# A recurrence in two groups: order of its parts, a product and a sum in two halves, other places for the tile operations

**Profile.** One profiled execution on the slowest core, in us unless ns is written; L12 is line 12 of the kernel. 1 busy time (PEld: TensorE's weight loads), 2 busy tenths in 40 slices (PEclk: granted clock), 3 DMA queues, 4 the chain that ended last, 5 costly groups with the idle time before them and its releaser, 6 DMA issues. The chain is left out here.

```text
span 8079.8 us, 271556 instructions
## 1 busy us (share of the span) xinstructions
PE 6099.3 (75%) x110960; PEld 5314.3 (66%) x110960; DVE 4380.2 (54%) x8175; ACT 4626.6 (57%) x12582; POOL 4108.8 (51%) x1564
## 2 busy tenths in 40 slices
PE   8988777777677777687776787776566666699999
PEld 6777666666566666676666666665455555588888
DVE  2222466566566666566666666665566556622222
ACT  4444566555565555565555565555676766544444
POOL 0000187676487777387767387776366655400000
PEclk9999898788888888898888888887778777799999
DMA  2222322221322221322221322222201110000000
GB/s 47 41 48 47 104 47 62 61 59 37 97 47 62 63 57 35 104 49 59 59 63 29 105 47 62 55 63 56 95 18 35 40 38 14 12 19 16 19 16 13
DMA packets 778773, 404.05 MB, mean 50 GB/s; under 512 B 687242, under 2 KB 728468, under 8 KB 772116
## 3 DMA queue, kind: packets, MB, share of 16 engines
q1 hardware_dynamic: 777620, 387.35, 20.0%
HBM read 188.07 MB, written 178.19 MB: 45 GB/s over the span
## 5 line engine op out<-in xcount | busy, mean ns | idle before, releaser
L312 DVE TENSOR_REDUCE sums<-prod 128x64 f32<-128x4288 f32 (+31 forms) x640 | 1948.9, 3045 | 533.4 <-issue 280.7
L1557 PE MATMUL ffn_up<-ffn_x2T,ffn_w 128*128 128x256 f32 x3200 | 885.5, 417 | 374.7 <-ACT ffn_hid L1611 373.6
L285 POOL TENSOR_TENSOR prod<-KU,expo 128x3840 f32<-128x3840 f32 x160 | 1147.7, 7173 | 0.0
L285 POOL TENSOR_TENSOR prod<-SA,expo 128x3840 f32<-128x3840 f32 x160 | 1146.8, 7167 | 0.0
L759 PE MATMUL xps<-X,PQ 64*64 64x64 f32 x20480 | 942.6, 240 | 265.4 <-ACT PQ L1127 212.7
L759 PEld LDWEIGHTS xps<-X,PQ 64*64 64x64 f32 x20480 | 828.6, 153 | 364.0 <-issue 363.4
L1611 ACT ACTIVATE ffn_hid<-ffn_up,ffn_b 128x256 f32<-128x256 f32 x1600 | 692.8, 471 | 640.2 <-PE ffn_up L1557 632.0
L270 POOL TENSOR_TENSOR prod<-KU,expo 128x576 f32<-128x576 f32 (+11 forms) x240 | 708.8, 2966 | 529.8 <-ACT expo L374 528.8
L1568 PEld LDWEIGHTS ffn_dn<-ffn_w,ffn_hid 128*128 128x128 f32 x6400 | 905.6, 219 | 84.5 <-ACT ffn_hid L1611 42.9
L786 PE MATMUL ring<-PQ 64*64 64x64 f32 x20480 | 923.2, 232 | 45.3 <-ACT kqT L1112 20.6
L1568 PE MATMUL ffn_dn<-ffn_w,ffn_hid 128*128 128x128 f32 x6400 | 910.5, 303 | 46.2 <-ACT ffn_hid L1611 40.1
(11 more groups left out here) (126 smaller groups left out, 10739.3 us busy)
## 6 DMA issues: line engine op xcount, KB each, us to landing
s_scratch<-level SPq DMA_DIRECT2D x640, 128.0 KB, 2.8
SA<-s_scratch SPq DMA_DIRECT2D x20, 2048.0 KB, 14.2
KU<-s_scratch SPq DMA_DIRECT2D x20, 2048.0 KB, 9.8
rk_scratch<-soft SPq DMA_DIRECT2D x160, 128.0 KB, 2.7
rkrow<-soft SPq DMA_DIRECT2D x80, 256.0 KB, 2.4
u_scratch<-X SPq DMA_DIRECT2D x160, 128.0 KB, 2.7
z_scratch<-zrow SPq DMA_DIRECT2D x160, 128.0 KB, 2.7
h_scratch<-Z SPq DMA_DIRECT2D x80, 256.0 KB, 3.2
```

Of the source, the lines that this page charges most:

```text
L285: pool.tensor_tensor(self.value_columns(g, t, m, D), self.state_of(g, t)[:, m:D, :], self.expo[g][:, m:D].unsqueeze(2).to_broadcast([P, D ...
L312: dve.tensor_reduce(self.sums[g][:, t % 2, :], self.value_columns(g, t, 0, columns(t)).rearrange("p s d -> p d s"), AX_X, ALU.add).then_in ...
L1557: pe.matmul(up[slot][:, 0:T], w1[:, e, f * P:(f + 1) * P], x2T[par][:], start=True, stop=True)\
```

**Old kernel.**

| what | value |
|---|---|
| median of 3 runs | 8094.71 us (8083.46 to 8098.73) |
| profiled execution, its own time | 8081.61 us |
| span of its trace | 8079.8 us |
| PE, PEld | 75%, 66% of the span |
| DVE, ACT, POOL | 54%, 57%, 51% of the span |
| granted TensorE clock, mean | 0.856 |

**Computes.**

```python
def rec_step(carry, inp):            # 64 steps, one after the other, for every (chain, head)
    R, h = carry                     # R is 64 x 64, h has 64 elements
    zt, kt, vt, bt = inp
    qh = jax.nn.softmax(h, axis=-1)
    v_old = jnp.einsum('bhij,bhj->bhi', R, kt)
    R = R + (bt * (vt - v_old))[..., :, None] * kt[..., None, :]
    h = zt + jnp.einsum('bhij,bhj->bhi', R, qh)
    return ((R, h), h)
```

**Patch.**

- `PARTS`: for steps 32 to 63 group 1 comes half a step behind group 0: its state part of step t-1 stands after group 0's key part of step t, and its key part of step t ahead of group 0's state part.
- The big product of a state-form step is two GpSimd instructions, over elements 0 to 31 and 32 to 63 of the result's columns; its sum is two VectorE instructions, and each waits for one half only (the semaphore `uprod_ok` then counts two for such a step).
- The tile operations stand at other fractions among the recurrence's parts on VectorE, ScalarE and GpSimd; the work in them is the same.

```diff
 KEY, SCORE, VALUE, STATE = range(4)
-PARTS = [(kind, t, g) for t in range(S) for kind in (KEY, SCORE, VALUE, STATE) for g in range(2)]
+PARTS = [(kind, t, g) for t in range(STATE_FIRST) for kind in (KEY, SCORE, VALUE, STATE) for g in range(2)]
+for t in range(STATE_FIRST, S):
+    PARTS += [(KEY, t, 0)] + ([(STATE, t - 1, 1)] if t > STATE_FIRST else []) + [(SCORE, t, 0), (VALUE, t, 0),
+                                                                              (KEY, t, 1), (STATE, t, 0),
+                                                                              (SCORE, t, 1), (VALUE, t, 1)]
+PARTS += [(STATE, S - 1, 1)]
...
+HALVES = (slice(0, D // 2), slice(D // 2, D))
+
+
+def products(x, t):
+
+    return (2 * S - STATE_FIRST) * x + t + max(0, t - STATE_FIRST)
...
-        pool.tensor_tensor(self.value_columns(g, t, m, D), self.state_of(g, t)[:, m:D, :],
-                           self.expo[g][:, m:D].unsqueeze(2).to_broadcast([P, D - m, D]), ALU.mult)\
-            .then_inc(self.uprod_ok[g], 1)
+        for half in HALVES:
+            pool.tensor_tensor(self.value_columns(g, t, m, D)[:, :, half], self.state_of(g, t)[:, m:D, half],
+                               self.expo[g][:, m:D].unsqueeze(2).to_broadcast([P, D - m, D // 2]), ALU.mult)\
+                .then_inc(self.uprod_ok[g], 1)
...
-        dve.wait_ge(self.uprod_ok[g], S * x + t + 1)
+        dve.wait_ge(self.uprod_ok[g], products(x, t) + 1)
...
-        dve.tensor_reduce(self.sums[g][:, t % 2, :], self.value_columns(g, t, 0, columns(t)).rearrange("p s d -> p d s"),
-                          AX_X, ALU.add).then_inc(self.sum_ok[g], 1)
+        values = self.value_columns(g, t, 0, columns(t)).rearrange("p s d -> p d s")
+        if state_form(t):
+            dve.tensor_reduce(self.sums[g][:, t % 2, HALVES[0]], values[:, HALVES[0], :], AX_X, ALU.add)
+            dve.wait_ge(self.uprod_ok[g], products(x, t) + 2)
+            dve.tensor_reduce(self.sums[g][:, t % 2, HALVES[1]], values[:, HALVES[1], :], AX_X, ALU.add)\
+                .then_inc(self.sum_ok[g], 1)
+        else:
+            dve.tensor_reduce(self.sums[g][:, t % 2, :], values, AX_X, ALU.add).then_inc(self.sum_ok[g], 1)
...
             def body(i, rest, ln, x, k):
-                recur(x, k, 0.00, 0.49)
+                recur(x, k, 0.000, 0.380)
                 if rest is not None:
                     normalise(rest, 0)
-                recur(x, k, 0.49, 0.53)
+                recur(x, k, 0.380, 0.420)
                 if rest is not None:
                     normalise(rest, 1)
...
```

More of the change, by code:

```diff
@@ L1020, in body @@
             def body(i, rest, ln, x, k):
-                recur(x, k, 0.00, 0.12)
+                recur(x, k, 0.000, 0.100)
                 if rest is not None:
                     rates(rest)
-                recur(x, k, 0.12, 0.14)
+                recur(x, k, 0.100, 0.120)
                 if rest is not None:
                     shift(rest, 0)
-                recur(x, k, 0.14, 0.18)
+                recur(x, k, 0.120, 0.160)
                 if rest is not None:
                     shift(rest, 1)
-                recur(x, k, 0.18, 0.32)
+                recur(x, k, 0.160, 0.260)
@@ L1032, in body @@
+                if rest is not None:
+                    sums(rest, 0)
+                recur(x, k, 0.260, 0.300)
                 if rest is not None:
                     shift(rest, 2)
-                recur(x, k, 0.32, 0.34)
+                recur(x, k, 0.300, 0.320)
                 if rest is not None:
-                    sums(rest, 0)
-                recur(x, k, 0.34, 0.36)
+                    sums(rest, 1)
+                recur(x, k, 0.320, 0.340)
                 if rest is not None:
@@ L1039, in body @@
                     scale_values(rest, 0)
[L1040 to L1043, removed]
+                recur(x, k, 0.340, 0.420)
                 if rest is not None:
                     sums(rest, 2)
-                recur(x, k, 0.42, 0.46)
+                recur(x, k, 0.420, 0.440)
                 if rest is not None:
                     scale_values(rest, 1)
-                recur(x, k, 0.46, 0.50)
+                recur(x, k, 0.440, 0.460)
@@ L1050, in body @@
                 if ln is not None:
                     norm1_stats(ln)
-                recur(x, k, 0.50, 0.58)
+                recur(x, k, 0.460, 0.520)
                 mask_causal_grams(i, 0)
-                recur(x, k, 0.58, 0.62)
+                recur(x, k, 0.520, 0.580)
+                mask_causal_grams(i, 1)
+                recur(x, k, 0.580, 0.600)
                 if ln is not None:
                     norm1(ln)
-                recur(x, k, 0.62, 0.68)
-                mask_causal_grams(i, 1)
@@ L1059, in body @@
-                recur(x, k, 0.68, 0.78)
+                recur(x, k, 0.600, 0.740)
                 if ln is not None:
                     norm2(ln)
-                recur(x, k, 0.78, 0.86)
+                recur(x, k, 0.740, 0.780)
                 if rest is not None:
                     mask_strict_grams(rest, 0)
-                recur(x, k, 0.86, 0.88)
+                recur(x, k, 0.780, 0.800)
                 if rest is not None:
                     mask_strict_grams(rest, 1)
-                recur(x, k, 0.88, 0.92)
+                recur(x, k, 0.800, 0.840)
@@ L1069, in body @@
                 if rest is not None:
                     mask_strict_grams(rest, 2)
-                recur(x, k, 0.92, 0.95)
+                recur(x, k, 0.840, 0.880)
                 if rest is not None:
                     mask_strict_grams(rest, 3)
-                recur(x, k, 0.95, 1.00)
+                recur(x, k, 0.880, 1.000)
             schedule(dve, prologue, body, lambda x: None)
@@ L1190, in body @@
             def body(i, rest, ln, x, k):
+                recur(x, k, 0.000, 0.020)
                 copy_first(i, 0)
-                recur(x, k, 0.000, 0.023)
+                recur(x, k, 0.020, 0.035)
                 copy_first(i, 1)
-                recur(x, k, 0.023, 0.047)
+                recur(x, k, 0.035, 0.050)
                 copy_first(i, 2)
-                recur(x, k, 0.047, 0.070)
+                recur(x, k, 0.050, 0.065)
                 copy_first(i, 3)
-                recur(x, k, 0.070, 0.093)
+                recur(x, k, 0.065, 0.080)
@@ L1199, in body @@
                 if rest is not None:
                     exp_rates(rest)
-                recur(x, k, 0.093, 0.117)
+                recur(x, k, 0.080, 0.100)
                 if rest is not None:
                     exp_rows(rest, 0)
-                recur(x, k, 0.117, 0.140)
-                round_(i, 0, x, k, 0.140, 0.280)
+                recur(x, k, 0.100, 0.110)
+                round_(i, 0, x, k, 0.110, 0.230)
                 if rest is not None:
                     exp_rows(rest, 1)
-                recur(x, k, 0.280, 0.300)
+                recur(x, k, 0.230, 0.250)
@@ L1209, in body @@
+                round_(i, 1, x, k, 0.250, 0.360)
                 if rest is not None:
                     exp_rows(rest, 2)
-                recur(x, k, 0.300, 0.320)
-                round_(i, 1, x, k, 0.320, 0.460)
-                round_(i, 2, x, k, 0.460, 0.620)
+                recur(x, k, 0.360, 0.400)
+                round_(i, 2, x, k, 0.400, 0.520)
+                recur(x, k, 0.520, 0.550)
                 if rest is not None:
                     copy_turned(rest)
-                recur(x, k, 0.620, 0.646)
+                recur(x, k, 0.550, 0.570)
@@ L1217, in body @@
                 copy_last(i, 0)
-                recur(x, k, 0.646, 0.671)
+                recur(x, k, 0.570, 0.585)
                 copy_x(i, 3, 0)
-                recur(x, k, 0.671, 0.697)
+                recur(x, k, 0.585, 0.600)
                 copy_last(i, 1)
-                recur(x, k, 0.697, 0.723)
+                recur(x, k, 0.600, 0.615)
                 copy_last(i, 2)
-                recur(x, k, 0.723, 0.749)
+                recur(x, k, 0.615, 0.630)
                 copy_x(i, 3, 1)
-                recur(x, k, 0.749, 0.774)
+                recur(x, k, 0.630, 0.645)
@@ L1227, in body @@
                 copy_last(i, 3)
-                recur(x, k, 0.774, 0.800)
+                recur(x, k, 0.645, 0.670)
                 copy_x(i, 4, 0)
-                recur(x, k, 0.800, 0.825)
+                recur(x, k, 0.670, 0.690)
                 copy_x(i, 4, 1)
-                recur(x, k, 0.825, 0.850)
+                recur(x, k, 0.690, 0.730)
                 copy_temp(i, 0)
-                recur(x, k, 0.850, 0.875)
+                recur(x, k, 0.730, 0.750)
                 copy_temp(i, 1)
-                recur(x, k, 0.875, 0.890)
+                recur(x, k, 0.750, 0.790)
@@ L1237, in body @@
                 if ln is not None:
                     norm2(ln)
-                recur(x, k, 0.890, 0.900)
+                recur(x, k, 0.790, 0.800)
                 if ln is not None:
                     scale_normedT(ln)
```

(28 more changed lines are left out.)

**Forecast.** The prediction took the recurrence's loop latency, not a full engine, to set the pace in state form. Saving 2.5 us x 32 steps x 5 pairs, 400 us, it forecast 7700 us, range 7450 to 7960.

**Outcome.** The edit saved 4.5% of the run time.

| | before | after |
|---|---|---|
| median | 8090.57 us (4 runs, 8083.46 to 8098.73) | 7718.19 us (4 runs, 7715.02 to 7739.71) |
| ratio | | 0.9545 (95% interval 0.9525 to 0.9565) |
| span of the profiled execution | 8079.8 us | 7718.3 us |
| PE, DVE, ACT, POOL busy | 75, 54, 57, 51% | 78, 56, 60, 54% |
| mean granted clock | 0.856 | 0.879 |

What follows compares the result with a forecast made beforehand.

Steps and rivals of the forecast that it cites:

- The recurrence's latency sets the pace, and the half step hides it: State-form steps: no engine is full; latency after a product isn't hidden; half a step apart, the other group's 7.2 us product hides it.
- a slack of some 3 us per group: State-form steps: half step and halves turn a slack near zero into some 3 us, enough to take up many tile operations.
- 2.5 us off a step, from the half step and the halves: State-form steps: of GpSimd's 6.6 us idle per 22.5 us step, a bit over a third goes, 2.5 us.
- The tiles' own chain becomes the limit: Tiles beside state form: 56 us each even alone, against some 75 now; their chain through ScalarE's copies keeps the remaining idle time.
- the way to a slower end: New places make TensorE wait for copies, its clock falls, 64 tiles lose 2 us each: 8220 us; chance of slower 0.08.
- Times 32 steps times 5 pairs: State form of all five pairs: 2.5 us saved in each of 32 steps per pair, 400 us together.
- Only the second half of the sum follows the product: State-form sum on VectorE: with halves, only about 2.3 us of its roughly 4.5 us comes after the product.
- The places give nothing to steps 0 to 31, and they are the risk: Steps 0 to 31 change only by places of tile operations, given no gain; new places could make TensorE wait for copies.

**Why the prediction held in its time, and which steps of it failed.**

**Main cause.** The recurrence's steps 32 to 63 ("state form") run in two groups that share GpSimd: each group's big product is followed by its sum on VectorE and its maximum and exp, and the next product needs that exp. Two parts of the change made the gain: the half step, with which GpSimd stands idle less, and the new places of the tiles' operations among the recurrence's. Setting the groups half a step apart took 163 us off by itself, the new places of the tile operations 152 us, and both together 389 us (7700.12 us against 8088.97 before). Cutting product and sum in halves took nothing off and cost 18 to 22 us in every combination. In the fifth pair, beside the expert batches, the half step lost 41 us: with the groups together there, the changed kernel took 7677.48 us.

**"The recurrence's latency sets the pace, and the half step hides it": right in direction, but only a part is hidden.** Before, GpSimd waited for group 0's exp once a step, and group 1, whose exp was done, waited for GpSimd: 3.97 us lay between its sum's end and its next product. At the same time group 0's sum began 9.25 us after its product. With the half step alone group 1's wait fell to 1.95 us and group 0's delay to 7.06. GpSimd's idle time for exps in the first four pairs' state form fell from 838 to 621 us, and that stretch from 738.1 to 686.7 us per pair. I expected a slack of some 3 us per group. There is none: in the change 12.8 us lie between a product's end and the same group's next small product (6.4 until the sum, 4.8 the sum, 1.6 after it), and the other group's two products cover 8.0 of them. The working named the sum, the maximum, the exp and a tile operation in the way, but gave no number to the delay before the sum, which is the largest of the three.

**"2.5 us off a step, from the half step and the halves": the size was luck.** With the whole change the state form fell by 83.5 us per pair, 2.6 us for each of 32 steps. But the half step gave only 51.4 us of it alone, 1.6 us a step, and half step and halves together 46.8 us, 1.5 a step. The rest came with the new places, to which the working gave nothing.

**"The tiles' own chain becomes the limit": not shown.** From the start of one pair to that of the next, by its 16 tiles, a tile took 74.4 us before and 68.0 after, where the trace has about 54 us for one alone, and GpSimd still waited 106.6 us for exps in the first pair's stretch. Nor did the way to a slower end come, with a falling clock and 2 us lost per tile: in that stretch the granted clock rose from 0.82 to 0.89.

**"Times 32 steps times 5 pairs": wrong, only four gained.** In the fifth pair, beside the expert batches, the state form grew from 847.6 to 894.5 us. I carried the tiles' stretch over to a stretch with another partner, without reading its own waits. There the delay before a sum rose (11.85 and 9.49 us before, 13.16 and 13.18 after, for groups 0 and 1), more than the 2.4 us that group 1 gained after its sum.

**"Only the second half of the sum follows the product": wrong, and it could be read beforehand.** The idle time before the sum on VectorE in the kernel before, by what ended it (us, times):

```profile
L312 DVE TENSOR_REDUCE sums<-prod x640: 275/3445/5022, 912.1 to 7012.4; 128x64 f32<-128x4224 f32 x20, 128x64 f32<-128x4352 f32 x20, 128x64 f32<-128x4480 f32 x20, 128x64 f32<-128x4608 f32 x20
its engine sat idle before it (us, times) until:
  issue: 280.7, 97
  ACT prod L339: 211.2, 59
  POOL prod L276: 38.5, 40
  POOL prod L285: 1.4, 1
```

L285 is the big product: one wait of 1.4 us in the whole kernel. The sum came long after the product's end, so there was nothing to overlap with its second half. With the halves alone, one sum of 320 began before its product's end.

What the sum waits for are the columns that ScalarE writes (L339). The waits under "issue" are of the same kind: of the 94 waits ahead of a state-form sum, all but the one for L285 ended less than 0.1 us after ScalarE's last column for that sum. The other 226 of the 320 sums had no wait: VectorE was still at an earlier instruction of its program. In the changed kernel VectorE is free sooner, and 251 of 320 sums wait, each until at most 0.5 us after ScalarE's last column:

```profile
L326 DVE TENSOR_REDUCE sums<-prod x320: 2330/2485/3730, 1313.3 to 6654.3; 128x32 f32<-128x2112 f32 x20, 128x32 f32<-128x2144 f32 x20, 128x32 f32<-128x2176 f32 x20, 128x32 f32<-128x2208 f32 x20
its engine sat idle before it (us, times) until:
  issue: 526.7, 144
  ACT prod L357: 227.5, 107
```

Beside the tiles that last column ended 6.0 us after the product on average, and the sum began 6.4 us after it. The timeline of the changed kernel shows such a wait, engine by engine, put in order of time (start us, us [idle before]):

```profile
1755.65 0.44 ACT L392 ACTIVATE expo<-sums,shift,einv 128x64 f32<-128x64 f32 x1
1756.26 1.13 POOL L294 TENSOR_TENSOR tailprod<-tailKU,expo 128x448 f32<-128x448 f32 x1 [0.89 <-ACT expo L392]
1757.35 7.24 POOL L297 TENSOR_TENSOR prod<-SA,expo 128x1920 f32<-128x1920 f32 x2
...
1760.05 0.59 ACT L1167 COPY level<-ring 128x512 f32<-128x512 f32 x1 [2.68 <-PE ring L866]
1760.54 1.61 ACT L357 ACTIVATE prod<-tailKU,scores 128x64 f32<-128x64 f32 x6
1761.98 0.40 ACT L357 ACTIVATE prod<-Z,esum 128x64 f32<-128x64 f32 x1
...
1762.47 2.52 DVE L326 TENSOR_REDUCE sums<-prod 128x32 f32<-128x2272 f32 x1 [5.11 <-issue]
...
1764.91 2.51 DVE L328 TENSOR_REDUCE sums<-prod 128x32 f32<-128x2272 f32 x1
1767.45 0.22 DVE L334 TENSOR_REDUCE minus_max<-sums 128x1 f32<-128x64 f32 x1
...
1768.09 0.44 ACT L392 ACTIVATE expo<-sums,shift,einv 128x64 f32<-128x64 f32 x1
...
1768.70 1.13 POOL L294 TENSOR_TENSOR tailprod<-tailKU,expo 128x448 f32<-128x448 f32 x1 [4.11 <-ACT expo L392]
```

The sum at 1762.47 belongs to the other group than the product that runs from 1757.35 on; its own was complete before 1756.26. ScalarE had to write seven of its columns first, and its program had a tile's copy in front of them, for which it stood 2.68 us until TensorE was done. Then come sum, maximum and exp, and GpSimd, idle for 4.11 us, goes on at 1768.70. The chain from one exp to the next, 12.4 us here, runs through ScalarE and VectorE and leaves GpSimd's 8.4 us of work out. That the 6.4 us of delay which are left come from this order on ScalarE is read from the trace; no run moved those columns by themselves.

The extra instruction shows in the sum: 4.78 us whole, 4.84 in halves (means beside the tiles). The Trainium skill, Perfetto Trace Analysis, section Optimizing Scalar/DVE Operations, gives a data-access overhead of about 60 ns for each VectorE instruction on SBUF; the trace's 0.06 us agrees. With some 0.07 us more for the product in two (7.22 against 7.15 us) that makes an estimated 17 us over the four pairs' 128 steps. Their state form grew by 18 us in all where the halves were added to the half step, and by 28 us where they came alone; the fifth pair's changed by less than 1 us.

**"The places give nothing to steps 0 to 31, and they are the risk": wrong.** Put at their new places alone, the tile operations took 152 us off: 12 us per pair in steps 0 to 31, 16 in state form, 10 between pairs. On top of the half step they are worth more, 228 us (7927.73 to 7700.12), 37 us per pair of it in state form. With the half step alone the median delay between product and sum was already 6.10 us for group 0, against 6.31 with the new places too, but its mean was 7.06 against 6.32: the new places took away the long stops (delays over 10 us, of either group: 61 of 256 with the half step alone, 7 with the new places too), not the common ones. What a tile operation at its old place held up in each of these was not tested.

**The sum.** Forecast were 400 us from five pairs of state form and nothing else. By the spans it came as 334 from four pairs' state form, 76 from their other steps and seams (where I had put nothing), and 48 lost in the fifth. The closeness of 7700 to 7718.19 us is luck in good part, errors that largely cancel: the term "5 pairs" was 127 us too high (80 expected of the fifth pair, 47 lost in its state form), the places gave 76 us outside state form, and inside it they made up what half step and halves fell short of 2.5 us a step.

**What to carry to other kernels.**

Before cutting a product and its consumer in halves, read what ended the consumer's own waits: if its producer is in that list once in 320 times, as here, the halves hide nothing and cost their instructions. Look also at what stands under "issue": here those waits ended with ScalarE's last column, the input that was late. Offsetting two dependent chains by half a step pays where the engines would otherwise stand together, but how much depends on what else is in the engines' programs: place the side work anew with it (together 389 us, alone 163 and 152), and price each stretch with its own partner, since the same offset lost 41 us beside the experts. By these numbers the half step beside the tiles alone, the new places and whole products would take about 7660 us (7677.48 less 18, an estimate); this was not run.

**What the runs showed of the hardware.**

TensorE's granted clock rose with no change to its work. It stands at one of two levels, 2.4 or 1.2 GHz, and a stretch has a mean of the two: in the first pair's state form from 0.82 to 0.89, with 11,838 and 11,869 matmuls on record in 743 and 657.5 us. TensorE's share of busy time there rose from 70 to 77%, and the busy time itself fell by 17 us. The half step alone lies between, with 0.86 and 516.6 us busy in 690 us. So where the engines around it kept TensorE waiting less, the clock was higher too; that the one causes the other was not tested.
